# Second mixing's queries, keys and values in a two-layer graph network: straight-line steps, three pairs in flight, two banks for the sums

## The chip, the cores and the metric

The kernel runs on one core of a Trainium2 chip. The metric is the device time of one execution in microseconds (us). A core has TensorE (PE, with weight loads shown as PEld), VectorE (DVE), ScalarE (ACT), GpSimd (POOL) and SyncE (SP). Each engine works through its own queue in program order, and engines wait for each other through semaphores. A difference of under about 0.3% of this kernel's time can't be told from none.

## The reference

Two layers of graph attention, a mixing and a mixture of experts over 3125 nodes of width 256, all in float32. The change lies in the mixing of the second layer, cut here to what matters:

```python
qkv = x @ W_qkv + b_qkv                      # x: normalized rows, 3125 x 256
q, k, v = jnp.split(qkv, 3, axis=2)
q = q - mean(q);  k = k - mean(k)            # over the 256 columns
q2 = q * q;  k2 = k * k
k2 = l2_normalize(k2 / (sum(k2) + 1e-7), axis=nodes)
q2 = l2_normalize(q2 / (sum(q2) + 1e-7), axis=columns)
kv = k2.T @ v                                # 256 x 256, over all nodes
t2 = (q2 @ kv) / sqrt(nodes)
return (v + t2) @ W_out + b_out
```

## The kernel before

The program is a row of stages, one `Room` each (its buffers and semaphores; at its end the semaphores are cleared and all engines meet at a barrier). The stage of this change is `mix1_keys` (L2907): it makes q, k and v for all nodes, keeps q and v on chip, and sums kv and the keys' squares. Before it runs `node_pass` of the last graph layer (lines from L2615 to L2874, tiles `np_...`), after it `mix1_out` (tiles `mo_...`), and then `normalize` (L885).

The 3125 nodes are 26 tiles of 128, taken as 13 pairs. One pair n goes through these steps:

- ACT copies the pair's rows to `un` (L2950), PE transposes them into the bank `pt` (`turn_pair`, L2002), ACT evicts to `xt` (L2947).
- PE projects: `pqk` in two banks, `pv` in one (L2990).
- DVE `centre`: adds the bias from the banks into `qk` (L3020, two instructions) and `v` (L3022), sums rows (L3024) and makes the negative mean (L3025).
- ACT squares the centred q and k with their row sums (L2956) and copies v out (L2960).
- DVE `scale`: three small instructions (L3043 to L3047) and one large one (L3048) give the normalized q and k.
- ACT squares k once more for the columns' norms (L2964), sums q's squares (L2967) and takes the root (L2970).
- PE multiplies k by v into the bank `pkv` (L2999) and sums k's squares into `pcs` (L3001).
- DVE `keep` writes q (L3030 to L3032); DVE `add` adds the banks to `kvm` and `colsq` (L3037, L3038).

What sets the order: `pair_steps` (L129) runs a step body in a hardware loop of two pairs a turn, with a few steps written out at either end. In step n, PE does the transposes of pair n + 1, the projection of pair n and then the multiplication of pair n - 1; DVE does `centre(n)`, `keep(n - 1)`, `add(n - 2)`, `scale(n)`; ACT does the eviction of pair n + 1, the copy of pair n + 2 and all its work for pair n. `qk`, `v`, `k2` and `xt` have two buffers each. `pt`, `pqk`, `pv`, `pkv` and `pcs` have one each, so the multiplication of pair n - 1 waits (through `kv_added`) until `add(n - 2)` has read the bank. The class `Marks` (L143) gives each semaphore a credit of 2 in a block of its own ahead of the stage, so that waits in a loop can be written for a variable n. ACT and PE start after the weights and the bias have landed (`loaded`).

Of the kernel before, what the change touches and what calls it, by code (L numbers as in the profile page):

```python
# [22 lines left out]
ALU = mybir.AluOpType  # L23
ACT = mybir.ActivationFunctionType
AX = mybir.AxisListType.X
ds = bass.ds
# [2880 lines left out]
def mix1_keys(nc, g, a):  # L2907


    with Room(nc, "mk") as r:  # L2910
        w = r.sbuf("w", [P, KD, 3 * D])
        bias = r.sbuf("bias", [P, 3 * D])
        un = r.sbuf("un", [P, 2, D])
        xt = r.sbuf("xt", [P, 2, KD, PW])
        qk = r.sbuf("qk", [P, 2, 2, 2, D])
        v = r.sbuf("v", [P, 2, 2, D])
        k2 = r.sbuf("k2", [P, 2, 2, D])
        junk = r.sbuf("junk", [P, 2, D])
        st = r.sbuf("st", [P, 4, 2, 2])
# [8 lines left out]
        m = Marks(nc, r, ("copied", "turned", "xt_ready", "projected", "v_ready", "centred", "squared", "k_ready", "k2_ready", "multiplied",  # L2928
                          "q_squared", "q_rooted", "kept", "q_kept", "kv_added"))
        chain = r.sems("step", 16)  # L2930


        with nc.Block() as block:
# [6 lines left out]

            @block.scalar
            def _(act):
                def step(n, slot):
                    if exists(n, 1, PAIRS):
                        m.done(act, "turned", n + 1)
                        m.done(act, "projected", n + 1, 2)
                        act.activation(xt[:, 1 - slot, :, :], pt[:, :, :], ACT.Copy).then_inc(m["xt_ready"], 1)  # L2947
                    if exists(n, 2, PAIRS):
                        m.done(act, "turned", n + 2, 1)
                        act.activation(un[:, :, :], rows_of(g.u, n + 2), ACT.Copy).then_inc(m["copied"], 1)  # L2950
                    if exists(n, 0, PAIRS):

                        m.done(act, "centred", n)
                        for t in range(2):
                            for j in range(2):
                                ins = act.activation(qk[:, slot, t, j, :], qk[:, slot, t, j, :], ACT.Square, bias=st[:, 2, t, j:j + 1],  # L2956
                                                     accum_out=st[:, 3, t, j:j + 1])
                        ins.then_inc(m["squared"], 1)
                        m.done(act, "v_ready", n)
                        act.activation(rows_of(g.v, n), v[:, slot, :, :], ACT.Copy).then_inc(m["kept"], 1)  # L2960

                        m.done(act, "k_ready", n)
                        m.done(act, "multiplied", n, 2)
                        act.activation(k2[:, slot, :, :], qk[:, slot, :, 1, :], ACT.Square).then_inc(m["k2_ready"], 1)  # L2964
                        m.done(act, "q_rooted", n, 1)
                        for t in range(2):
                            ins = act.activation(junk[:, t, :], qk[:, slot, t, 0, :], ACT.Square, accum_out=qn[:, slot, 0, t:t + 1])  # L2967
                        ins.then_inc(m["q_squared"], 1)
                        m.done(act, "q_squared", n)
                        act.activation(qn[:, slot, 1, :], qn[:, slot, 0, :], ACT.Sqrt).then_inc(m["q_rooted"], 1)  # L2970

                act.wait_ge(loaded, 32)
                pair_steps(act, step, 2, 0)
# [3 lines left out]
            @block.tensor  # L2977
            def _(pe):
                def step(n, slot):
                    if exists(n, 1, PAIRS):  # L2980
                        m.done(pe, "copied", n + 1)
                        m.done(pe, "xt_ready", n)
                        turn_pair(pe, g, pt, un).then_inc(m["turned"], 1)
                    if exists(n, 0, PAIRS):
                        m.done(pe, "xt_ready", n)
                        m.done(pe, "v_ready", n, 1)
                        for t in range(2):
                            for dst, c in ((pqk[t][:, :, :], slice(0, 2 * D)), (pv[:, t, :], slice(2 * D, 3 * D))):
                                for k in range(KD):
                                    mm = pe.matmul(dst, xt[:, slot, k, t * P:(t + 1) * P], w[:, k, c], start=(k == 0), stop=(k == KD - 1))  # L2990
                        mm.then_inc(m["projected"], 1)
                    if exists(n, -1, PAIRS):
                        other = 1 - slot
                        m.done(pe, "k_ready", n, 1)
                        m.done(pe, "k2_ready", n, 1)
                        m.done(pe, "kv_added", n, 2)
                        for c in range(KD):
                            for t in range(2):
                                pe.matmul(pkv[:, c, :], qk[:, other, t, 1, c * P:(c + 1) * P], v[:, other, t, :], start=(t == 0), stop=(t == 1))  # L2999
                            for t in range(2):  # L3000
                                mm = pe.matmul(pcs[:, c:c + 1], k2[:, other, t, c * P:(c + 1) * P], g.ones[:, 0:1], start=(t == 0), stop=(t == 1))  # L3001
                        mm.then_inc(m["multiplied"], 1)

                pe.wait_ge(loaded, 32)
                pair_steps(pe, step, 1, 1)

            @block.vector
            def _(dve):
                full = [P, 2, 2, D]
                s, rs, cent, sq = (st[:, j, :, :] for j in range(4))  # L3010

                def centre(n, slot):
                    link = Chain(dve, chain[0:2], n + 1)
                    m.done(dve, "projected", n)

                    m.done(dve, "multiplied", n, 2)
                    m.done(dve, "kept", n, 2)
                    m.done(dve, "q_kept", n, 2)
                    for t in range(2):
                        ins = dve.tensor_tensor(qk[:, slot, t, :, :], pqk[t][:, :, :], bias[:, 0:2 * D].rearrange("p (a b) -> p a b", a=2), ALU.add)  # L3020
                    ins.then_inc(chain[8], 1)
                    dve.tensor_tensor(v[:, slot, :, :], pv[:, :, :], over(bias[:, 2 * D:3 * D], 1, [P, 2, D]), ALU.add).then_inc(m["v_ready"], 1)  # L3022
                    dve.wait_ge(chain[8], n + 1)
                    link(dve.tensor_reduce(s, qk[:, slot, :, :, :], AX, ALU.add))  # L3024
                    dve.tensor_scalar(cent, s, -1.0 / D, None, ALU.mult).then_inc(m["centred"], 1)  # L3025

                def keep(n, slot):
                    link = Chain(dve, chain[2:4], n + 1)
                    m.done(dve, "q_rooted", n)
                    link(dve.tensor_scalar(qn[:, slot, 1, :], qn[:, slot, 1, :], 1e-12, None, ALU.max))  # L3030
                    link(dve.reciprocal(qn[:, slot, 1, :], qn[:, slot, 1, :]))
                    dve.tensor_tensor(rows_of(g.q, n), qk[:, slot, :, 0, :], over(qn[:, slot, 1, :], 2, [P, 2, D]), ALU.mult).then_inc(m["q_kept"], 1)  # L3032

                def add(n):
                    m.done(dve, "multiplied", n)
                    m.done(dve, "kv_added", n, 1)
                    dve.tensor_tensor(g.kvm[:, :, :], g.kvm[:, :, :], pkv[:, :, :], ALU.add)  # L3037
                    dve.tensor_tensor(colsq[:, :], colsq[:, :], pcs[:, :], ALU.add).then_inc(m["kv_added"], 1)  # L3038

                def scale(n, slot):  # L3040
                    link = Chain(dve, chain[4:7], n + 1)
                    m.done(dve, "squared", n)
                    link(dve.tensor_scalar(s, sq, 1e-7, None, ALU.add))  # L3043
                    link(dve.reciprocal(rs, s))

                    valid = g.valid[:, 2 * n:2 * n + 2] if isinstance(n, int) else g.valid[:, ds(n * 2, 2)]
                    link(dve.tensor_tensor(rs[:, :, 1], rs[:, :, 1], valid, ALU.mult))  # L3047
                    dve.tensor_tensor(qk[:, slot, :, :, :], qk[:, slot, :, :, :], over(rs, 3, full), ALU.mult).then_inc(m["k_ready"], 1)  # L3048

                def step(n, slot):  # L3050
                    if exists(n, 0, PAIRS):
                        centre(n, slot)
                    if exists(n, -1, PAIRS):
                        keep(n - 1, 1 - slot)
                    if exists(n, -2, PAIRS):
                        add(n - 2)
# [487 lines left out]
```

## Time and profile before

| | us |
|---|---|
| median of 3 runs | 6554.75 (6537.32 to 6557.75) |
| time of the profiled execution | 6537.67 |
| its span in the trace | 6535.9 |
| from the last instruction of the stage ahead (ends 5920.94) to the stage's last (ends 6147.47) | 226.5 |

Over the whole span PE is busy 73%, DVE 71%, ACT 53% and POOL 50%. These shares mix many stages; the stage of the change is 3.5% of the span, and in it POOL does nothing and DMA only loads the weights at its start. In a timeline row the columns are: start in us, busy us of the merged group, engine, line, operation, written tile <- read tiles, shape, count, and in brackets the idle time of the engine before it with what ended it. In a row of windows they are: the window, its length, busy us and instruction count of PE, PEld, DVE, ACT and POOL, the granted TensorE clock as a share of 2.4 GHz (0.50 is 1.2 GHz), the DMA share and GB/s.

### The profile page before, as it was taken

How to read it: one execution, taken by the hardware profiler on the slowest of the kernel's cores; microseconds unless marked ns; L12 is line 12 of the kernel's file. 1: busy time of each engine (PE TensorE's matmuls, PEld its weight loads, DVE VectorE, ACT ScalarE, POOL GpSimd, SP SyncE). 2: the span in 40 equal slices, each digit the busy share in tenths (PEclk: the TensorE clock that was granted, in tenths of full speed). 3: DMA queues.
4: the chain of work that ended last, by engine and by line, in shares of the span. 5: the costliest groups of instructions: out<-in, count | busy, mean ns of one | idle time of the engine just before them, and what ended most of it. 6: DMA issues, size and time to landing. Idle time of an engine off the chain costs nothing. (4 is left out here: it accounts for less than half of the span.)

```text
span 6535.9 us, 99912 instructions
## 1 busy us (share of the span) xinstructions
PE 4792.2 (73%) x19239; PEld 3544.4 (54%) x19239; DVE 4619.3 (71%) x7803; ACT 3457.7 (53%) x11445; POOL 3245.4 (50%) x3615
## 2 busy tenths in 40 slices
PE   0126546999922997788888779999778999976747
PEld 0114444556612885566666556666546666654536
DVE  5842796676744433599999569999659999954444
ACT  0012562333311332388888449999728999943223
POOL 0137775555521110477777557777647777740000
PEclk9997776898966998899999889999989999998779
DMA  2112214888821100499999559999748999940000
GB/s 81 52 42 73 61 30 135 250 250 239 262 83 51 49 2 15 159 278 280 280 281 285 146 181 273 274 275 274 213 117 262 275 275 274 274 107 8 3 16 20
DMA packets 772648, 1062.53 MB, mean 163 GB/s; under 512 B 162417, under 2 KB 617446, under 8 KB 772222
## 3 DMA queue, kind: packets, MB, share of 16 engines
q1 hardware_dynamic: 590050, 615.65, 29.3%
q0 software_dynamic: 129056, 389.87, 22.8%
q10 hardware_dynamic: 53312, 54.60, 2.4%
q14 instruction: 166, 1.36, 0.1%
q8 instruction: 64, 1.05, 0.1%
HBM read 720.59 MB, written 337.54 MB: 162 GB/s over the span
## 5 line engine op out<-in xcount | busy, mean ns | idle before, releaser
L2372 POOL DMA_INDIRECT at_kv<-kvrows,at_pick x1176 | 1141.0, 970 | 658.1 <-issue 322.4
L2441 ACT ACTIVATE at_kv<-at_kv,at_att 128x64 f32<-128x64 f32 x4704 | 1238.0, 336 | 7.4 <-DVE at_att L2523 7.4
L2422 PE MATMUL at_pm<-at_wv,at_same 128*128 128x256 f32 x4704 | 1211.4, 380 | 0.0
L2420 PE MATMUL at_pm<-at_kv,at_same 128*128 128x320 f32 x2352 | 876.5, 454 | 246.8 <-ACT at_new L2461 225.8
L2488 DVE TENSOR_TENSOR at_qk<-at_pq,at_kv 128x1536 f32<-128x1536 f32 x588 | 1030.2, 1752 | 26.9 <-PE at_pq L2409 26.3
L2494 DVE TENSOR_REDUCE at_own<-at_qk 128x24 f32<-128x1536 f32 x588 | 1032.3, 1756 | 10.3
L2422 PEld LDWEIGHTS at_pm<-at_wv,at_same 128*128 128x128 f32 x4704 | 897.2, 191 | 249.5 <-issue 3.0
L2441 ACT ACTIVATE at_wv<-at_kv,at_att 128x64 f32<-128x64 f32 x3528 | 955.5, 335 | 0.0
L2409 PE MATMUL at_pq<-at_qw,at_here 128*128 128x256 f32 x2352 | 628.0, 391 | 138.4 <-DMA at_qw<-places 111.3
L2420 PEld LDWEIGHTS at_pm<-at_kv,at_same 128*128 128x128 f32 x2352 | 401.5, 190 | 493.2 <-issue 258.5
L2384 POOL TENSOR_TENSOR at_wv<-at_kv,at_att 128x512 f32<-128x512 f32 x588 | 620.0, 1054 | 0.0
L2409 PEld LDWEIGHTS at_pq<-at_qw,at_here 128*128 128x128 f32 x2352 | 449.9, 194 | 232.0 <-issue 164.9
L963 POOL DMA_INDIRECT first_rec<-recs,first_o_pick x392 | 394.5, 1006 | 150.2 <-issue 120.5
L2461 ACT ACTIVATE at_new<-at_pm 128x640 f32<-128x640 f32 x588 | 402.7, 685 | 117.9 <-DMA o_sums<-at_new 107.1
L1699 ACT ACTIVATE ga_enc<-ga_penc 128x512 f32<-128x512 f32 x196 | 117.0, 597 | 414.2 <-PE ga_penc L1630 411.7
L1610 POOL DMA_INDIRECT g_u<-table,ga_ids x200 | 215.2, 1076 | 180.7 <-DMA ga_ids<-first_o_pick 97.8
L1640 PE MATMUL ga_pq<-g_ut,ga_here 128*128 128x264 f32 x784 | 248.7, 446 | 67.0 <-issue 45.8
L1610 POOL DMA_INDIRECT g_ut<-table,ga_ids x192 | 206.0, 1073 | 166.1 <-DMA ga_ids<-first_o_pick 93.4
L2382 POOL TENSOR_TENSOR at_wv<-at_kv,at_att 128x128 f32<-128x128 f32 x588 | 241.2, 410 | 42.0 <-DVE at_att L2523 30.5
L1666 PE MATMUL ga_pm<-ga_prod,g_u 128*128 128x272 f32 x784 | 248.5, 443 | 6.7 <-ACT ga_new L1694 5.1
L1630 PE MATMUL ga_penc<-ga_ew,ga_attr 33*128 33x256 f32 x784 | 248.9, 442 | 0.4 <-DVE ga_attr L1770 0.4
L2193 ACT ACTIVATE ex_h<-ex_p,ex_b 128x256 f32<-128x256 f32 x312 | 128.6, 466 | 224.0 <-PE ex_p L2125 224.0
(661 smaller groups left out, 8043.7 us busy)
## 6 DMA issues: line engine op xcount, KB each, us to landing
o_sums<-at_new SPq DMA_DIRECT2D x588, 320.0 KB
at_qw<-places SPq DMA_DIRECT2D x1176, 128.0 KB
o_sums<-ga_new ACTq DMA_DIRECT2D x196, 272.0 KB
g_ut<-places SPq DMA_DIRECT2D x392, 132.0 KB
at_here<-masks SPq DMA_DIRECT2D x196, 256.0 KB, 4.0
ga_spread<-o_ranks SPq DMA_DIRECT2D x98, 256.0 KB
at_spread<-o_ranks SPq DMA_DIRECT2D x98, 256.0 KB, 4.9
masks<-at_here SPq DMA_DIRECT2D x98, 256.0 KB, 5.1
```

Of the source, the lines that this page charges most:

```text
L963: pool.indirect_dma_start(out=g.rec[:, t, :], out_offset=None, in_=g.recs[:, :], in_offset=bass.IndirectOffsetOnAxis(ap=g.o0.pick[:, t:t + ...
L1610: pool.indirect_dma_start(out=srow(c)[:, t, :], out_offset=None, in_=g.table0[:, :], in_offset=bass.IndirectOffsetOnAxis(ap=ids[:, s, k:k ...
L1630: mm = pe.matmul(penc[:, t, :], attr[:, s, :], ew[:, (b + ENC) % GP * 2 + t, :], start=True, stop=True)
L2372: pool.indirect_dma_start(out=kv[:, c, t, 0:KV], out_offset=None, in_=g.kvrows[:, :], in_offset=bass.IndirectOffsetOnAxis(ap=pick[:, c // ...
L2384: pool.tensor_tensor(wv[:, c % 4, :, 1, :].rearrange("p t (s d) -> p t s d", d=DG), over(kv[:, c, :, (2 * G1 - 1) * DG:2 * G1 * DG], 2, [P ...
L2409: mm = pe.matmul(pq[c % 2][:, t, :], here[:, c // 2, k * P:(k + 1) * P], qw[:, c % 4, t, :], start=True, stop=True)
L2420: pe.matmul(p[:, 0:SUM1], picks, kv[:, c, t, 2 * G1 * DG:KV + D], start=True, stop=False)
L2422: mm = pe.matmul(p[:, DG:SUM1], picks, wv[:, c % 4, t, h, :], start=False, stop=(h == G1 - 2))
L2441: ins = act.activation(made, kv[:, c, t, (G1 + h) * DG:(G1 + h + 1) * DG], ACT.Copy, scale=att[:, c // 2 % 2, k, h:h + 1])
L2461: act.activation(new[:, c, :, :], pm[c][:, :, 0:SUM1], ACT.Copy).then_inc(e["kept"], 1)
L2488: dve.tensor_tensor(qk[:, b % 2, :, :, :, :], over(qs, 3, [P, 2, HG, G1, DG]), over(ks, 2, [P, 2, HG, G1, DG]), ALU.mult).then_inc(e["pair ...
L2494: dve.tensor_reduce(sc[:, b // 2 % 2, b % 2 * 8:b % 2 * 8 + 8, 0:G1], qk[:, b % 2, :, :, :, :].rearrange("p t h k d -> p (t h) k d"), AX, ...
```

## The change

- The hardware loop is gone: all 13 pairs' steps stand one after another in the program, waits are written with constants, `Marks` and its credit block are gone (a wait for a pair below 0 is left out), and 16 step semaphores become 3.
- `turn` transposes straight from the rows `g.u`; the ACT copies to `un` and the mark `copied` go.
- PE in step n: `turn(n + 1)`, `project(n)`, `multiply(n - 2)` (was n - 1). `pkv` and `pcs` have two banks each, so `multiply(n)` waits for `add(n - 2)`, not `add(n - 1)`.
- DVE in step n: `keep(n - 2)`, `scale(n - 1)`, `centre(n)`, `add(n - 3)`. ACT in step n: `take(n + 1)` (the eviction), `norm(n - 1)`, `square(n)`.
- `qk` and `v` have three buffers, `st` two. `project(n)` waits for `qk_ready(n - 1)` and `v_ready(n - 1)`.
- PE turns the first pair, and ACT evicts it, without waiting for `loaded`.

The core of the diff; the arithmetic of each instruction stays as it was:

```diff
-        un = r.sbuf("un", [P, 2, D])
-        qk = r.sbuf("qk", [P, 2, 2, 2, D])
-        v = r.sbuf("v", [P, 2, 2, D])
+        qk = r.sbuf("qk", [P, 3, 2, 2, D])
+        v = r.sbuf("v", [P, 3, 2, D])
...
-        pkv = r.psum("pkv", [P, KD, D])
-        pcs = r.psum("pcs", [P, KD])
+        pkv = [r.psum(f"pkv{s}", [P, KD, D]) for s in range(2)]
+        pcs = [r.psum(f"pcs{s}", [P, KD]) for s in range(2)]
...
+                def turn(n):
+                    done(pe, "xt_ready", n - 1)
...
+                            mm = pe.transpose(pt[:, k, t * P:(t + 1) * P], g.u[:, 2 * n + t, k * P:(k + 1) * P], g.ident[:, :])
...
+                def project(n):
+                    done(pe, "xt_ready", n)
+                    done(pe, "qk_ready", n - 1)
+                    done(pe, "v_ready", n - 1)
...
+                def multiply(n):
+                    done(pe, "k_ready", n)
+                    done(pe, "k2_ready", n)
+                    done(pe, "kv_added", n - 2)
...
+                turn(0)
+                pe.wait_ge(loaded, 32)
+                for n in range(PAIRS + 2):
+                    if within(n + 1):
+                        turn(n + 1)
+                    if within(n):
+                        project(n)
+                    if within(n - 2):
+                        multiply(n - 2)
...
+                def take(n):
+                    done(act, "turned", n)
+                    done(act, "projected", n - 2)
...
+                def norm(n):
+                    done(act, "k_ready", n)
+                    done(act, "multiplied", n - 2)
...
+                take(0)
+                for n in range(PAIRS + 1):
+                    if within(n + 1):
+                        take(n + 1)
+                    if within(n - 1):
+                        norm(n - 1)
+                    if within(n):
+                        square(n)
...
+                def centre(n):
+                    done(dve, "projected", n)
+                    done(dve, "multiplied", n - 3)
+                    done(dve, "kept", n - 3)
+                    done(dve, "q_kept", n - 3)
...
-                pair_steps(dve, step, 0, 2)
+                for n in range(PAIRS + 3):
+                    if within(n - 2):
+                        keep(n - 2)
+                    if within(n - 1):
+                        scale(n - 1)
+                    if within(n):
+                        centre(n)
+                    if within(n - 3):
+                        add(n - 3)
```

## Rows read from the trace of the kernel before

**Rows 1.** Windows: the whole stage, then 17 us near its start.
```profile
5921.00:6150.00 229.00, 153.82 (x468) 105.87 (x468) 86.68 (x188) 70.30 (x223) 0.00 (x0) 0.73 0.02 5
5940.00:5957.00 17.00, 14.19 (x56) 8.86 (x54) 10.94 (x22) 9.80 (x33) 0.00 (x0) 1.00 0.01 1
```
**Rows 2.** Waits of the stage: who waited for whom, us in total, times, longest.
```profile
DVE mk_qk L3020 <- PE mk_pv L2990: 101.0, 12, 11.0
...
PE mk_pkv L2999 <- DVE mk_colsq L3038: 58.5, 12, 5.3
```
**Rows 3.** Timeline of DVE: the starts of `centre` for pairs 0, 1, 2 and 12.
```profile
5940.14 1.29 DVE L3020 TENSOR_TENSOR mk_qk<-mk_pqk,mk_bias 128x512 f32<-128x512 f32 x2 [16.47 <-issue]
5947.61 1.29 DVE L3020 TENSOR_TENSOR mk_qk<-mk_pqk,mk_bias 128x512 f32<-128x512 f32 x2 [0.27 <-PE mk_pv L2990]
5956.82 1.29 DVE L3020 TENSOR_TENSOR mk_qk<-mk_pqk,mk_bias 128x512 f32<-128x512 f32 x2 [2.01 <-PE mk_pv L2990]
...
6128.60 1.29 DVE L3020 TENSOR_TENSOR mk_qk<-mk_pqk,mk_bias 128x512 f32<-128x512 f32 x2 [9.81 <-PE mk_pv L2990]
```
**Rows 4.** Timeline, one step in the middle of the loop.
```profile
6026.28 1.29 DVE L3020 TENSOR_TENSOR mk_qk<-mk_pqk,mk_bias 128x512 f32<-128x512 f32 x2 [10.85 <-PE mk_pv L2990]
...
6031.38 2.07 PE L2999 MATMUL mk_pkv<-mk_v,mk_qk 128*128 128x256 f32 x4 [5.33 <-DVE mk_colsq L3038]
...
6036.68 1.88 PE L2990 MATMUL mk_pqk<-mk_w,mk_xt 128*128 128x512 f32 x4
```
**Rows 5.** Timeline of PE near the stage's start: multiplication, transposes, two half projections.
```profile
5948.18 1.10 PE L2999 MATMUL mk_pkv<-mk_v,mk_qk 128*128 128x256 f32 x4 [0.61 <-issue]
...
5950.79 0.63 PE L2002 MATMUL mk_pt<-g_ident,mk_un 128*128 128x128 f32 x4
...
5951.26 1.88 PE L2990 MATMUL mk_pqk<-mk_w,mk_xt 128*128 128x512 f32 x4
...
5953.84 1.88 PE L2990 MATMUL mk_pqk<-mk_w,mk_xt 128*128 128x512 f32 x4
```
**Rows 6.** Timeline of PE in the loop: multiplication, then the transposes.
```profile
6047.17 2.05 PE L2999 MATMUL mk_pkv<-mk_v,mk_qk 128*128 128x256 f32 x4 [5.17 <-DVE mk_colsq L3038]
...
6052.29 1.09 PE L2002 MATMUL mk_pt<-g_ident,mk_un 128*128 128x128 f32 x4
```
**Rows 7.** Timeline of the stage's end: last pair's second square, its multiplication, its sums.
```profile
6135.84 0.63 ACT L2964 ACTIVATE mk_k<-mk_qk 128x512 f32<-128x512 f32 x1 [1.38 <-DVE mk_qk L3048]
...
6139.81 2.04 PE L2999 MATMUL mk_pkv<-mk_v,mk_qk 128*128 128x256 f32 x4 [0.94 <-DVE mk_colsq L3038]
...
6145.10 0.69 DVE L3037 TENSOR_TENSOR m_kvm<-m_kvm,mk_pkv 128x512 f32<-128x512 f32 x1 [5.43 <-PE mk_pcs L3001]
```
**Rows 8.** Timeline of the stage's head, from the last instruction of the stage ahead.
```profile
5920.25 0.69 DVE L2874 TENSOR_TENSOR g_x<-g_x,np_o 128x512 f32<-128x512 f32 x1
...
5923.18 0.48 DVE L3060 MEMSET m_kvm<- 128x512 f32 x1 [2.24 <-PEq L116]
...
5928.45 0.63 ACT L2950 ACTIVATE mk_un<-g_u 128x512 f32<-128x512 f32 x1 [11.85 <-DMA mk_bias<-in_mb_dram]
...
5932.37 3.62 PE L2990 MATMUL mk_pqk<-mk_w,mk_xt 128*128 128x512 f32 x4
...
5942.17 1.96 PE L2990 MATMUL mk_pqk<-mk_w,mk_xt 128*128 128x512 f32 x4 [1.79 <-DVE mk_v L3022]
```
**Rows 9.** Timeline: first instruction of `normalize`, a stage without a credit block.
```profile
6216.89 7.09 DVE L885 TENSOR_REDUCE norm_st<-g_x 128x26 f32<-128x6656 f32 x1 [1.15 <-PEq L83]
```
**Rows 10.** Windows: `node_pass`, already straight-line, and `mix1_out`, a loop.
```profile
5820.00:5900.00 80.00, 77.92 (x371) 58.20 (x371) 62.17 (x125) 38.74 (x108) 21.27 (x22) 1.00 0.19 47
...
6160.00:6210.00 50.00, 48.71 (x269) 42.82 (x268) 28.63 (x43) 12.35 (x22) 0.00 (x0) 1.00 0.00 0
```
**Rows 11.** Timeline of PE in `node_pass`: transposes from the rows themselves, and a gap.
```profile
5861.88 0.60 PE L2707 MATMUL np_pt<-g_ident,g_ut 128*128 128x128 f32 x4
...
5866.12 1.97 PE L2732 MATMUL np_pb<-np_w,np_h 128*128 128x256 f32 x8 [0.46 <-DVEq L2872]
```

More of the change, by code:

```diff
@@ L2924, in mix1_keys, with done @@
         pv = r.psum("pv", [P, 2, D])
-        pkv = r.psum("pkv", [P, KD, D])
-        pcs = r.psum("pcs", [P, KD])
+        pkv = [r.psum(f"pkv{s}", [P, KD, D]) for s in range(2)]
+        pcs = [r.psum(f"pcs{s}", [P, KD]) for s in range(2)]
         loaded, zeroed, last, rooted, asked = (r.sem(n) for n in ("loaded", "zeroed", "last", "rooted", "asked"))
-        m = Marks(nc, r, ("copied", "turned", "xt_ready", "projected", "v_ready", "centred", "squared", "k_ready", "k2_ready", "multiplied",
-                          "q_squared", "q_rooted", "kept", "q_kept", "kv_added"))
-        chain = r.sems("step", 16)
+        m = {n: r.sem(n) for n in ("turned", "xt_ready", "projected", "qk_ready", "v_ready", "centred", "squared", "k_ready", "k2_ready", "multiplied",
+                                   "q_squared", "q_rooted", "kept", "q_kept", "kv_added")}
+        step_c, step_s, step_k = (r.sem(n) for n in ("step_c", "step_s", "step_k"))
+        def done(eng, name, n):
+            if n >= 0:
+                eng.wait_ge(m[name], n + 1)
+        within = lambda n: 0 <= n < PAIRS
         with nc.Block() as block:
@@ L2941, in _ @@
             @block.scalar
             def _(act):
[L2943 to L2970, printed above, removed]
@@ L2972, in _, with square @@
-                act.wait_ge(loaded, 32)
-                pair_steps(act, step, 2, 0)
+                def take(n):
+                    done(act, "turned", n)
+                    done(act, "projected", n - 2)
+                    act.activation(xt[:, n % 2, :, :], pt[:, :, :], ACT.Copy).then_inc(m["xt_ready"], 1)
+                def square(n):
+                    done(act, "centred", n)
+                    for t in range(2):
+                        for j in range(2):
+                            ins = act.activation(qk[:, n % 3, t, j, :], qk[:, n % 3, t, j, :], ACT.Square, bias=st[:, n % 2, 2, t, j:j + 1],
+                                                 accum_out=st[:, n % 2, 3, t, j:j + 1])
+                    ins.then_inc(m["squared"], 1)
+                    done(act, "v_ready", n)
+                    act.activation(g.v[:, 2 * n:2 * n + 2, :], v[:, n % 3, :, :], ACT.Copy).then_inc(m["kept"], 1)
@@ new lines, in norm @@
+                def norm(n):
+                    done(act, "k_ready", n)
+                    done(act, "multiplied", n - 2)
+                    act.activation(k2[:, n % 2, :, :], qk[:, n % 3, :, 1, :], ACT.Square).then_inc(m["k2_ready"], 1)
+                    done(act, "q_squared", n - 1)
+                    for t in range(2):
+                        ins = act.activation(junk[:, t, :], qk[:, n % 3, t, 0, :], ACT.Square, accum_out=qn[:, n % 2, 0, t:t + 1])
+                    ins.then_inc(m["q_squared"], 1)
+                    done(act, "q_squared", n)
+                    act.activation(qn[:, n % 2, 1, :], qn[:, n % 2, 0, :], ACT.Sqrt).then_inc(m["q_rooted"], 1)
@@ L2974, in _ @@
+                take(0)
[6 more added lines that the diff above has]
+                        square(n)
                 act.wait_ge(asked, 1)
                 act.activation(colsq[:, :], colsq[:, :], ACT.Sqrt).then_inc(rooted, 1)
[L2977 to L3005, printed above, removed]
@@ L3007, in _ @@
             @block.vector
             def _(dve):
[L3009 to L3018, printed above, removed]
-                    for t in range(2):
[L3020 to L3032, printed above, removed]
-                def add(n):
[L3035 to L3056, printed above, removed]
-                    if exists(n, 0, PAIRS):
-                        scale(n, slot)
+                def centre(n):
[3 more added lines that the diff above has]
+                    done(dve, "q_kept", n - 3)
+                    for t in range(2):
+                        ins = dve.tensor_tensor(qk[:, n % 3, t, :, :], pqk[t][:, :, :], bias[:, 0:2 * D].rearrange("p (a b) -> p a b", a=2), ALU.add)
+                    ins.then_inc(m["qk_ready"], 1)
+                    dve.tensor_tensor(v[:, n % 3, :, :], pv[:, :, :], over(bias[:, 2 * D:3 * D], 1, [P, 2, D]), ALU.add).then_inc(m["v_ready"], 1)
+                    done(dve, "qk_ready", n)
+                    dve.tensor_reduce(st[:, n % 2, 0, :, :], qk[:, n % 3, :, :, :], AX, ALU.add).then_inc(step_c, 1)
+                    dve.wait_ge(step_c, n + 1)
+                    dve.tensor_scalar(st[:, n % 2, 2, :, :], st[:, n % 2, 0, :, :], -1.0 / D, None, ALU.mult).then_inc(m["centred"], 1)
@@ new lines, in scale @@
+                def scale(n):
+                    s, rs, sq = (st[:, n % 2, j, :, :] for j in (0, 1, 3))
+                    done(dve, "squared", n)
+                    dve.tensor_scalar(s, sq, 1e-7, None, ALU.add).then_inc(step_s, 1)
+                    dve.wait_ge(step_s, 3 * n + 1)
+                    dve.reciprocal(rs, s).then_inc(step_s, 1)
+                    dve.wait_ge(step_s, 3 * n + 2)
+                    dve.tensor_tensor(rs[:, :, 1], rs[:, :, 1], g.valid[:, 2 * n:2 * n + 2], ALU.mult).then_inc(step_s, 1)
+                    dve.wait_ge(step_s, 3 * n + 3)
+                    dve.tensor_tensor(qk[:, n % 3, :, :, :], qk[:, n % 3, :, :, :], over(rs, 3, [P, 2, 2, D]), ALU.mult).then_inc(m["k_ready"], 1)
@@ new lines, in keep @@
+                def keep(n):
+                    done(dve, "q_rooted", n)
+                    dve.tensor_scalar(qn[:, n % 2, 1, :], qn[:, n % 2, 1, :], 1e-12, None, ALU.max).then_inc(step_k, 1)
+                    dve.wait_ge(step_k, 2 * n + 1)
+                    dve.reciprocal(qn[:, n % 2, 1, :], qn[:, n % 2, 1, :]).then_inc(step_k, 1)
+                    dve.wait_ge(step_k, 2 * n + 2)
+                    dve.tensor_tensor(g.q[:, 2 * n:2 * n + 2, :], qk[:, n % 3, :, 0, :], over(qn[:, n % 2, 1, :], 2, [P, 2, D]), ALU.mult).then_inc(m["q_kept"], 1)
@@ L3060, in _ @@
+                def add(n):
+                    done(dve, "multiplied", n)
+                    done(dve, "kv_added", n - 1)
+                    dve.tensor_tensor(g.kvm[:, :, :], g.kvm[:, :, :], pkv[n % 2][:, :, :], ALU.add)
+                    dve.tensor_tensor(colsq[:, :], colsq[:, :], pcs[n % 2][:, :], ALU.add).then_inc(m["kv_added"], 1)
                 dve.memset(g.kvm[:, :, :], 0.0)
@@ L3063, in _ @@
                 dve.wait_ge(loaded, 32)
-                pair_steps(dve, step, 0, 2)
-                dve.wait_ge(m["kv_added"], PAIRS + 2)
+                for n in range(PAIRS + 3):
[7 more added lines that the diff above has]
+                        add(n - 3)
+                done(dve, "kv_added", PAIRS - 1)
                 dve.sem_inc(asked)
```

18 lines of the change are left out of this document (17 added, 1 removed).

## The prediction

> **What bounds the kernel now.** The stage is read first by its window, then by its waits, then by one step of its timeline. The window [rows 1] shows PE busy 153.8 of 229 us, at a mean granted clock of 0.73; DVE is busy 86.7 us, or 6.7 a pair, and ACT 70.3, or 5.4 a pair. No engine is full, so the bound is a chain. The waits name it [rows 2]: DVE's `centre` waits 101.0 us for the projection, and PE's multiplication 58.5 us for DVE's sums. These are two halves of one ring. In a step of the loop [rows 4], `centre`, `keep` and `add` take 5.10 us (6026.28 to 6031.38), the multiplication and the transposes 5.30 (to 6036.68), and the projection fills the rest up to the next `centre`. PE stands idle 5.33 us ahead of the multiplication, because the one bank of sums is not read yet; DVE stands idle 10.85 us, because the projection is queued behind that multiplication. Pairs 2 to 12 come every 17.18 us (5956.82 to 6128.60, ten steps [rows 3]).
>
> The idle time costs twice. Near the start the granted clock is 1.00, the full 2.4 GHz [rows 1], and the multiplication takes 2.61 us, from its start to that of the transposes behind it [rows 5]. In the loop, right after 5.17 us of idle, it takes 5.12 us (6047.17 to 6052.29 [rows 6]), 1.96 times as long: the clock is then at its lower level of 1.2 GHz, and rises again only during the projection.
>
> **The change, part by part.**
>
> *PE's work in a step.* At the full clock: multiplication 2.61, transposes 0.47 (5950.79 to 5951.26), half a projection 2.58 (5951.26 to 5953.84), so 5.16 for all of it [rows 5]. The sum is 8.24 us. PE's instructions stay the same in number and shape; transposing straight from the rows costs 0.60 us busy for four [rows 11] against 0.63 from the copy [rows 5]: nothing.
>
> *Does PE wait in the new order?* Take T as the end of projection n, and a step of 8.24. (a) `project(n + 1)` needs `pqk` and `pv` read. DVE begins 0.25 us after the projection, and three adds end some 1.9 us later (1.29 for two, 0.6 for the third): T + 2.2. PE has `multiply(n - 2)` and `turn(n + 2)` ahead of it, until T + 3.08. Hidden, with 0.9 to spare. The added wait on `qk_ready` costs nothing, since `v_ready` follows it on the same engine. (b) DVE must be free at T. From a `centre` to the end of its `scale`, with ACT's squares between, it is 7.24 us (6128.60 to ACT's next square at 6135.84 [rows 3, 7]); `add` and `keep` lie inside it as before, in the time of ACT's squares. So DVE's ring is about 7.3 us, 0.9 under PE's. (c) `multiply(n - 2)` needs k's square of pair n - 2, which is done 7.24 + 0.63 = 7.87 us after that pair's `centre`: one whole step before PE comes to it. (d) `add(n - 4)` is queued behind `centre(n - 1)` on DVE and ends about T - 4. (e) `norm(n - 1)` stands ahead of `square(n)` on ACT, but it can start when `scale(n - 1)` ends, which is before `centre(n)`, and its 1.7 us or so end inside that `centre`. ACT has 5.4 - 0.6 = 4.8 us a step, as the copy of 0.63 [rows 8] goes. So what is late next is PE itself, and the other engines wait for it.
>
> *What the clock will be.* Two stages of this trace have PE as full as that, and both show 1.00: `node_pass`, already straight-line, with PE busy 77.9 of 80 us, and `mix1_out` with 48.7 of 50 [rows 10]. The former also has repeated gaps of 0.46 us [rows 11]. I take 1.00.
>
> *The steps.* Ten steps from pair 2 on take 10 x 8.24, less 0.47 for the last, which has no pair left to transpose: 81.9 against 171.8, a gain of 89.9 us. The two first steps have no multiplication to hide the adds behind. From pair 0 to 1 stays 7.47 (5940.14 to 5947.61 [rows 3]); from 1 to 2 becomes the same 7.47 for 9.21: 1.7 gained.
>
> *Head.* The credit block goes. Between two stages DVE stands 2.24 us here [rows 8], and 1.15 us ahead of a stage without such a block [rows 9]: between 0 and 1.1 gained, I take 1.0, the row of like kind. The loads land that much earlier. From landing to the first projection it was 3.92 us (5928.45 to 5932.37 [rows 8]): copy, transposes, eviction, copy, transposes. Now only the transposes of pair 1 are left, at the lower clock 0.47 x 1.96 = 0.9. Gain 3.0. Head: 4.0.
>
> *Tail.* From the last `centre` to the stage's end it was 18.87 us (6128.60 to 6147.47 [rows 3] and the table), since two multiplications followed each other through one bank. Now: 7.87 to the last square; the last multiplication to its `add`, which was 5.29 us (6139.81 to 6145.10 [rows 7]), or 2.9 at the full clock; and the end of 2.37 (6145.10 to 6147.47). PE idles some 3 us before it, between 1.79 us, after which the full clock still held [rows 8, 1], and 5.17, after which it did not [rows 6]. So 13.1 or 15.5; I take the middle, 14.3. Gain 4.5.
>
> *Straight-line code.* PE's program for the stage grows from 7 written steps to 15. No row shows a price: `node_pass` runs so with 97% of PE busy [rows 10]. Loops' register waits go. Bounds: -2 to +3 us for the stage; I take 0.
>
> *Sum.* 89.9 + 1.7 + 4.0 + 4.5 = 100.1 us. Later stages move earlier as they are. The profiled execution becomes 6537.67 - 100.1 = 6437.6. The median of the runs lies 17.1 above that execution, so the forecast for a median is 6554.75 - 100 = 6455.
>
> **The rivals.**
>
> *The projection's banks stay single.* The wait for the sums goes, and the wait for `centre`'s adds comes instead, because DVE comes late to it: the ring of projection, adds, squares and scale would then set the pace. Against it: 0.9 us of slack at both places. Its price is read from the one step before in which the queues met at the full clock, 9.21 us (5947.61 to 5956.82 [rows 3]): ten times 0.97 more, 6465.
>
> *The clock does not hold.* The mean granted clock stays at the old stage's 0.73 [rows 1]: 8.24 / 0.73 = 11.3 us a step, 31 us lost, 6486. If it stays at the lower level all through, 16.2 us a step, 80 us lost, 6535. Against it: rows 10. The Trainium skill's "TensorE: Matmul & The Clock Gate", section "A second HAM failure mode: psum-queue depth-cycling", says that cycling through PSUM banks each iteration can leave PE idle in small pieces often enough that its clock swings between its two levels. By that rule two banks for the sums would bring the first of these times; the trace of `node_pass` does not bear it out, with 0.46 us gaps at a granted clock of 1.00.
>
> *The steps run one after another, slower than before.* If a wait closes a ring through all three pairs (PE's queue holds `project(n + 1)` behind a `multiply(n - 2)` that waits for ACT, whose queue holds that square behind an eviction waiting for PE), a step is 7.87 to the second square, 5.3 for the multiplication and 10.1 for the projection, both at the lower clock: 23.3, or 6.1 more than before, ten times, less the 10 of head, first steps and tail: 6606. It turns slower from a step of 18.2 us on. Against it: (c) and (e), where each wait asks for something a step old.
>
> **How the numbers follow.** Forecast 0.80, by itself 6433 to 6466. Single banks 0.07. The clock swinging 0.06, low all through 0.03. Slower 0.03, with 0.01 left over. The range goes from 6433 (the lowest run less the full-clock tail and the code's gain: 6537 - 104) to 6486, the swinging clock. All but the last of these end over 0.3% (20 us, about what a measurement can tell from no change) under 6555, save the low clock at 6535, which is on that edge: faster 0.93, same 0.04, slower 0.03.
>
> **What would show it.** Right: starts of `centre` 8.2 to 8.4 us apart from pair 2 on; PE idle under 0.3 us ahead of each multiplication and projection; granted clock over 0.95 from pair 1 to pair 11; DVE waiting for the projection about 1 us a step; stage of 125 to 130 us. Wrong: PE idle ahead of `project` with `centre`'s adds named as the cause (first rival), steps over 9 us with PE busy throughout at a clock under 0.9 (second), multiplications waiting for ACT (third). A step of 8.24 depends on the full clock most of all.

## The result, and the profile after

The kernel after takes 6442.56 us (median of 4 runs, 6440.42 to 6458.17) and the kernel before 6548.51 us beside it: a ratio of 0.9844, with a 95% interval of 0.982 to 0.9868. The forecast was 6455 us, in a range of 6433 to 6486. The profiled execution took 6441.05 us.

In its trace the stage begins at 5926.61, with the end of the last instruction of the stage ahead, and ends at 6051.67: 125.1 us where it was 226.5, a gain of 101.5. The span fell a little less, by 96.6 us from 6535.9 to 6439.3, since the stage began 5.7 us later: the stages ahead, which the change does not touch, took that much longer in this execution.

| us | before | after | after, second profile |
|---|---|---|---|
| stage | 226.5 | 125.1 | 125.0 |
| head, up to the first `centre` | 19.20 | 13.67 | 15.55 |
| pair 0 to 1, 1 to 2 | 7.47, 9.21 | 7.47, 7.47 | 7.47, 7.47 |
| pair 2 to 12, ten steps | 171.78 | 81.31 | 81.31 |
| tail, from the last `centre` | 18.87 | 15.14 | 13.17 |

First the windows, which answer to [rows 1]: the stage, then 90 us of it. Columns as there: the window, its length, busy us of PE, PEld, DVE, ACT and POOL, the granted clock, the DMA share and GB/s.

```profile
5922.00:6052.00 130.00, 114.04 (x476) 81.19 (x476) 88.92 (x192) 61.90 (x210) 0.00 (x0) 0.95 0.03 10
5940.00:6030.00 90.00, 86.63 (x374) 60.88 (x373) 69.94 (x148) 51.77 (x176) 0.00 (x0) 1.00 0.00 1
```

PE is busy 86.6 of 90 us at a clock of 1.00 (2.4 GHz), where the stage before had a mean of 0.73. The instructions of DVE and ACT have the durations they had.

The waits of the stage answer to [rows 2]: who waited for whom, us in total, times, longest.

```profile
DVE mk_qk L3030 <- PE mk_pv L2959: 21.9, 13, 12.0
...
PE mk_pqk L2959 <- DVE mk_v L3032: 3.4, 2, 1.7
```

Of the 21.9 us for which `centre` still waits, 12.0 are the one wait at the start of the stage, which the 101.0 us of before leave out (there the profile names no engine as the cause of that wait, 16.47 us [rows 3]). Like for like it is 9.9 us for 101.0. PE's 58.5 us for the read of the bank are down to a single wait of 1.55 us in the tail. The 3.4 us are the two first steps, which have no multiplication to work on meanwhile.

The starts of `centre` for pairs 0, 1, 2, 3 and 12, from DVE's timeline, answer to [rows 3].

```profile
5940.28 1.29 DVE L3030 TENSOR_TENSOR mk_qk<-mk_pqk,mk_bias 128x512 f32<-128x512 f32 x2 [12.04 <-PE mk_pv L2959]
5947.75 1.29 DVE L3030 TENSOR_TENSOR mk_qk<-mk_pqk,mk_bias 128x512 f32<-128x512 f32 x2 [0.27 <-PE mk_pv L2959]
5955.22 1.29 DVE L3030 TENSOR_TENSOR mk_qk<-mk_pqk,mk_bias 128x512 f32<-128x512 f32 x2 [0.27 <-PE mk_pv L2959]
5963.39 1.29 DVE L3030 TENSOR_TENSOR mk_qk<-mk_pqk,mk_bias 128x512 f32<-128x512 f32 x2 [0.97 <-PE mk_pv L2959]
...
6036.53 1.29 DVE L3030 TENSOR_TENSOR mk_qk<-mk_pqk,mk_bias 128x512 f32<-128x512 f32 x2 [0.58 <-PE mk_pv L2959]
```

From pair 2 on a step takes 8.17 us, nine times over, and 7.78 for the last, which has no transposes. DVE waits 0.97 us in each. PE's part of one such step answers to [rows 5]: multiplication, transposes, projection, and the next multiplication.

```profile
5963.19 1.03 PE L2968 MATMUL mk_pkv<-mk_v,mk_qk 128*128 128x256 f32 x4
...
5965.72 0.64 PE L2949 MATMUL mk_pt<-g_ident,g_u 128*128 128x128 f32 x4
5966.20 1.88 PE L2959 MATMUL mk_pqk<-mk_w,mk_xt 128*128 128x512 f32 x4
...
5971.36 1.03 PE L2968 MATMUL mk_pkv<-mk_v,mk_qk 128*128 128x256 f32 x4
```

No bracket stands in them: PE goes from one to the next without a pause. 2.53 + 0.48 + 5.16 = 8.17 us, so the step is now PE's own work.

### The profile page after: what moved, and what is told of

Same layout as the page of the kernel before. It is cut to its first block and busy times, and to the rows that moved or that the text cites. A ratio compares the mean times of both kernels' runs of the same rounds, so it can differ in the third digit from the quotient of the medians.

```text
span 6439.3 us, 99725 instructions
## 1 busy us (share of the span) xinstructions
PE 4763.5 (74%) x19239; PEld 3525.9 (55%) x19239; DVE 4616.9 (72%) x7803; ACT 3448.9 (54%) x11432; POOL 3246.6 (50%) x3615
```

## The experiments

Two theories of the old step of 17.18 us stood against each other, and both say that the kernel after has removed its cause. By the first, the wait itself cost the time. By the second, half of it was the clock, which falls through the idle time and so makes the work beside it slower. A further question was which part of the change the gain hangs on: the second bank, the third pair, the copy left out, or the code written out.

**Two banks alone, in the loop of the kernel before.** The loop, the credit block, the copy and two pairs at work stay.

```diff
-        pkv = r.psum("pkv", [P, KD, D])
-        pcs = r.psum("pcs", [P, KD])
+        pkv = [r.psum(f"pkv{s}", [P, KD, D]) for s in range(2)]
+        pcs = [r.psum(f"pcs{s}", [P, KD]) for s in range(2)]
...
-                    m.done(pe, "kv_added", n, 2)
+                    m.done(pe, "kv_added", n, 3)
```

> The kernel before with one part of the change alone: two banks for the sums, chosen by the loop's slot, so that the multiplication of a pair waits for the sums of the pair two behind. The hardware loop, two pairs at work, the copy of the rows and the order of all engines stay. Theory (the one bank of sums closed the ring, and the ring's idle time lowered the clock; the loop, the third pair and the copy hardly matter): PE finds the second square of pair n-1 ready 7.87 + 0.25 = 8.1 us after the end of projection n-1, just when it has ended projection n, so steps of 8.2 to 8.6 us from pair 2 on at a granted clock of 1.00; stage 131 to 138 us for 226.5; about 6443 to 6465. Rival (without the third pair PE runs into the square it needs, or the loop's register waits cost): steps over 10 us, stage over 150 us, over 6475.

Measured: 6455.03 us (median of 4, 6447.07 to 6468.61), a ratio of 0.9859 (0.9842 to 0.9875); stage 134.9 us. Its steps from pair 2 on alternate between 7.97 and 8.97 us, 8.47 for two taken together. One window of its loop, and PE's waits for a square from 5960 to 6035:

```profile
5950.00:6040.00 90.00, 88.36 (x385) 62.11 (x386) 69.00 (x150) 56.85 (x185) 0.00 (x0) 1.00 0.00 0
```
```profile
PE mk_pkv L2999 <- ACT mk_k L2964: 1.6, 5, 0.4
```

The two banks alone bring 91.6 of the 101.5 us of stage. Of the other 9.9, the head gives 5.5 (19.13 to 13.67 us), and the twelve steps 4.5 (100.74 to 96.25). Of these, 1.7 are the second step and 2.8 the ten behind it, in which every second multiplication comes some 0.35 us ahead of the square it needs. The tail gives nothing (15.04 and 15.14).

**One bank again, with all else as in the kernel after.** This undoes one part alone.

```diff
-        pkv = [r.psum(f"pkv{s}", [P, KD, D]) for s in range(2)]
-        pcs = [r.psum(f"pcs{s}", [P, KD]) for s in range(2)]
+        pkv = [r.psum("pkv", [P, KD, D])] * 2
+        pcs = [r.psum("pcs", [P, KD])] * 2
...
-                    done(pe, "kv_added", n - 2)
+                    done(pe, "kv_added", n - 1)
```

> The changed kernel with one bank for the sums again (the multiplication of a pair waits for the sums of the pair one behind); all else stays. Theory, waiting: these sums stand behind centre(n) on DVE, so PE idles from the end of projection n for 0.25 + 3.2 + 0.85 = 4.2 us; with the clock at 1.00 a step is 8.17 + 4.2 = 12.4 us and the stage 167 us. Theory with the clock: after 4.2 us idle the clock is at its lower level for the multiplication (5.1 for 2.5) and part of the projection (7 for 5.2), and a step is 16 to 17.5 us, the stage 205 to 220 us, nearly the time of before. Rival (straight-line code and the third pair bring the gain, not the second bank): steps stay under 9 us.

Measured: 6526.76 us (one run), stage 213.2 us, steps from pair 3 on of 15.8 at first and then 16.7 to 17.1. A window of the steps; the wait behind it; and PE's timeline of one step:

```profile
5963.00:6110.00 147.00, 111.27 (x310) 75.68 (x311) 57.85 (x125) 41.88 (x143) 0.00 (x0) 0.70 0.00 0
```
```profile
PE mk_pkv L2968 <- DVE mk_colsq L3061: 36.6, 9, 4.1
```
```profile
6032.61 2.04 PE L2968 MATMUL mk_pkv<-mk_v,mk_qk 128*128 128x256 f32 x4 [4.07 <-DVE mk_colsq L3061]
...
6037.72 1.09 PE L2949 MATMUL mk_pt<-g_ident,g_u 128*128 128x128 f32 x4
6038.61 3.52 PE L2959 MATMUL mk_pqk<-mk_w,mk_xt 128*128 128x512 f32 x4
```

A step close to the old one is back, in straight-line code and with three pairs at work. PE idles 4.07 us a step. Had that been all, the step would be 8.17 + 4.07 = 12.2 us. The multiplication also takes 5.11 us for 2.53 (6032.61 to 6037.72), the transposes 0.89 for 0.48 and the first half of `pqk` 3.52 for 1.88, at a mean clock of 0.70. A step is 17.02 us here (6028.59 to 6045.61 from `centre` to `centre`), so of the 8.85 us that it costs more, 4.07 are idle time. The rest, 4.8, is the clock, but for some 0.2 us that the restart behind a pause costs (11.14 less 8.17 and 2.73, in the run with `add` in the middle, below). The theory of the clock holds.

**One bank, but `add(n - 3)` ahead of `centre(n)` on DVE.** The edit above, and this:

```diff
+                    if within(n - 3):
+                        add(n - 3)
                     if within(n):
                         centre(n)
-                    if within(n - 3):
-                        add(n - 3)
```

> As with one bank, but DVE adds the sums of pair n-3 ahead of centre(n) and not behind it. Theory (it is not the number of banks but where the sums stand in DVE's queue): the sums are read before projection n ends, PE does not wait, and the step is the larger of PE's 8.17 and DVE's ring of 7.24 + 0.25 + 0.8 = 8.3 us: 8.2 to 8.6, stage 125 to 131 us. Rival (one bank cannot do it, since the sums and the next multiplication must take turns): steps of 11 us or more, stage over 150 us.

Measured: 6449.94 us (one run), steps of 8.17 and 8.29 in turn, stage 131.9 us. A step in the timeline, DVE's and PE's rows in order of time:

```profile
5989.07 0.68 DVE L3060 TENSOR_TENSOR m_kvm<-m_kvm,mk_pkv 128x512 f32<-128x512 f32 x1
...
5990.04 1.03 PE L2968 MATMUL mk_pkv<-mk_v,mk_qk 128*128 128x256 f32 x4
...
5990.24 1.29 DVE L3030 TENSOR_TENSOR mk_qk<-mk_pqk,mk_bias 128x512 f32<-128x512 f32 x2 [0.42 <-PE mk_pv L2959]
```

The bank is read in the time in which DVE would wait for the projection, and the multiplication finds it free. The steps are as good as with two banks. So what cost the time was not one bank as such, but that its read stood behind a `centre` that waits for a projection queued ahead of the next multiplication. The stage is 6.9 us longer than after's, a little outside what was expected: 6.1 of that is the tail (21.3 us), where the last two multiplications still take turns on the one bank, after 5.14 us of idle time and at a mean clock of 0.53.

**Two pairs at work, two banks.** `multiply(n - 1)` and `add(n - 2)` in step n.

```diff
-                    if within(n - 2):
-                        multiply(n - 2)
+                    if within(n - 1):
+                        multiply(n - 1)
...
-                    if within(n - 3):
-                        add(n - 3)
+                    if within(n - 2):
+                        add(n - 2)
```

> The changed kernel with the multiplication of pair n-1, not n-2, behind projection n, and the sums of pair n-2 behind centre(n): two pairs at work in a step. Theory (the third pair only gives slack): the second square of pair n-1 is ready 8.1 us after the end of projection n-1, PE ends projection n after 8.17: steps of 8.2 to 8.5 us, stage 124 to 130 us, the end of the stage 1 to 3 us shorter since one multiplication less is left over. Rival (the third pair is what hides the chain): PE waits for ACT's square in each step, steps over 9.5 us, stage over 140 us.

Measured: 6457.7 us (one run), steps of 8.17 and 8.24 in turn, stage 127.6 us. PE's first multiplication, then the ends of the second step and of the first steady one, from DVE's timeline:

```profile
5961.81 1.10 PE L2968 MATMUL mk_pkv<-mk_v,mk_qk 128*128 128x256 f32 x4 [0.57 <-ACT mk_k L3003]
...
5970.26 1.29 DVE L3030 TENSOR_TENSOR mk_qk<-mk_pqk,mk_bias 128x512 f32<-128x512 f32 x2 [1.79 <-PE mk_pv L2959]
5978.43 1.29 DVE L3030 TENSOR_TENSOR mk_qk<-mk_pqk,mk_bias 128x512 f32<-128x512 f32 x2 [0.97 <-PE mk_pv L2959]
```

The third pair is worth some 0.04 us a step and 1.5 us once: the second step is 8.99 us (from 5961.27) for 7.47, since the first multiplication comes a step earlier, has 0.57 us to wait for its square, and 2.53 us of work where PE would else wait 1.63 us for `centre`'s adds. The shorter end that was expected did not show: the tail is 15.63 us.

**One bank, `add(n - 3)` in the middle of `centre(n)`.** This makes a shorter idle time than the second experiment, to see how much of it the clock bears. `add` goes behind the three adds of `centre` that read the projection's banks, ahead of its row sums.

```diff
                     dve.tensor_tensor(v[:, n % 3, :, :], pv[:, :, :], over(bias[:, 2 * D:3 * D], 1, [P, 2, D]), ALU.add).then_inc(m["v_ready"], 1)
+                    between()
                     done(dve, "qk_ready", n)
```

> One bank for the sums again, but DVE reads it in the middle of centre(n), after the three adds and ahead of the row sums. PE's idle time in each step falls from the 4.05 us of the run with one bank by the row sums and the mean, 1.33 us, to 2.7 us. It tells what idle time alone costs from what the clock adds. If 2.7 us once a step leaves the clock at its upper level: steps of 8.17 + 2.7 = 10.9 us, stage 150 to 156 us. If the clock falls as after 4.05 us: multiplication 5.1, transposes 0.9, projection about 7, and 2.7 to 3: steps of 15.3 to 16 us, stage 195 to 205 us.

Measured: 6500.76 us (one run), stage 181.0 us, one step of 11.14 us and then 14.48 and 12.82 in turn. PE's timeline from the step of 11.14 us on, then windows of that step, of the whole, of PE's resuming, and of 1 us a little later:

```profile
5970.17 1.10 PE L2968 MATMUL mk_pkv<-mk_v,mk_qk 128*128 128x256 f32 x4 [2.73 <-DVE mk_colsq L3062]
...
5995.80 1.77 PE L2968 MATMUL mk_pkv<-mk_v,mk_qk 128*128 128x256 f32 x4 [2.73 <-DVE mk_colsq L3062]
...
6000.55 1.88 PE L2959 MATMUL mk_pqk<-mk_w,mk_xt 128*128 128x512 f32 x4
...
6008.61 1.10 PE L2968 MATMUL mk_pkv<-mk_v,mk_qk 128*128 128x256 f32 x4 [2.73 <-DVE mk_colsq L3062]
...
6013.52 3.40 PE L2959 MATMUL mk_pqk<-mk_w,mk_xt 128*128 128x512 f32 x4
```
```profile
5966.00:5982.00 16.00, 10.54 (x45) 7.18 (x44) 10.39 (x21) 6.33 (x22) 0.00 (x0) 1.00 0.00 1
5990.00:6080.00 90.00, 70.89 (x236) 48.52 (x234) 43.78 (x94) 29.33 (x101) 0.00 (x0) 0.82 0.00 1
6008.00:6009.00 1.00, 0.39 (x2) 0.40 (x3) 1.00 (x3) 0.00 (x0) 0.00 (x0) 1.00 0.00 0
6010.00:6011.00 1.00, 1.00 (x3) 0.89 (x4) 0.76 (x2) 1.00 (x5) 0.00 (x0) 0.50 0.00 0
```

The idle time is 2.73 us each step, as small as was meant. Behind the first such pause, at 5970.17, the clock stays at 1.00, and the step shows what idle time alone costs: 11.14 us, where 8.17 + 2.73 = 10.9 was expected. Neither theory gave the steps behind it. Against 11.14 the clock costs 1.7 us more in one step and 3.3 in the next. At 6008.61 PE resumes at a clock of 1.00; from 6010 on it is 0.50, with PE at work, and the first half of `pqk` still takes 3.40 us. In the step before, the clock was back by then (1.88 us). So the first pause of 2.73 us left the clock as it was, and each one in the steps behind it lost it, for a longer and a shorter stretch in turn.

**The copy put back.** ACT copies each pair's rows to `un` again, and the transposes read it.

```diff
+                def copy(n):
+                    done(act, "turned", n - 1)
+                    act.activation(un[:, :, :], g.u[:, 2 * n:2 * n + 2, :], ACT.Copy).then_inc(m["copied"], 1)
...
                         take(n + 1)
+                    if within(n + 2):
+                        copy(n + 2)
```

> The changed kernel with ACT's copy of the rows put back ahead of the transposes, one buffer, one copy a pair. Theory (ACT has 4.8 of 8.17 us to do, so 0.62 more hides): steps stay at 8.17 to 8.25 us, stage 124 to 128 us. Rival (the copy delays ACT's eviction or squares, and PE waits): steps over 8.5 us, stage over 130 us.

Measured: 6430.93 us (one run), steps of 8.17, stage 124.8 us. The copy, 0.61 us a step, lies in ACT's spare time. Nor does it show in the head, 15.41 us beside 15.55 in the second profile of after (in both the first half of `pqk` takes 3.62 us): here the copies of the first pairs no longer wait for the loads. Of the copy's part in the old head it was that wait, and not the copy, that cost.

**PE relieved: POOL adds up the squares.** With the step now PE's own work, this takes some of it away. Of each pair, the four multiplications of k's squares with ones go; POOL adds the pairs' squares to one tile, and PE sums that once at the end.

```diff
-                        for t in range(2):
-                            mm = pe.matmul(pcs[n % 2][:, c:c + 1], k2[:, n % 2, t, c * P:(c + 1) * P], g.ones[:, 0:1], start=(t == 0), stop=(t == 1))
...
+            @block.gpsimd
+            def _(pool):
+                pool.wait_ge(zeroed, 1)
+                for n in range(PAIRS):
+                    done(pool, "k2_ready", n)
+                    done(pool, "k2_added", n - 1)
+                    pool.tensor_tensor(acc[:, :, :], acc[:, :, :], k2[:, n % 2, :, :], ALU.add).then_inc(m["k2_added"], 1)
```

> A version beyond both: GpSimd, idle in this stage, adds the keys' squares of all pairs into one buffer, and TensorE sums it over the nodes once at the end, so that 8 of 16 matrix instructions of each multiplication go (those with one column). Theory (PE's own work sets the step): the step falls by what they take, 0.7 to 0.8 us, until DVE's ring of 7.24 + 0.25 bounds it: 7.4 to 7.6 us, stage 115 to 119 us, 6 to 10 us under the changed kernel, which is about 0.1% and may not show in the whole time. Rival (GpSimd's adds slow DVE down, or ACT waits for them): DVE's instructions longer than before, steps of 8.1 us or more, stage 124 us or more.

Measured: 6442.65 us (median of 4, 6427.9 to 6453.4), a ratio to the kernel before of 0.9836 (0.9814 to 0.9858); stage 117.5 us, all twelve steps 7.47 us. One step in the timeline, rows of all engines in order of time:

```profile
5988.39 1.29 DVE L3041 TENSOR_TENSOR mk_qk<-mk_pqk,mk_bias 128x512 f32<-128x512 f32 x2 [0.27 <-PE mk_pv L2960]
...
5988.86 1.27 POOL L2992 TENSOR_TENSOR mk_acc<-mk_acc,mk_k 128x512 f32<-128x512 f32 x1 [6.20 <-ACT mk_k L3014]
...
5989.60 0.68 DVE L3043 TENSOR_TENSOR mk_v<-mk_pv,mk_bias 128x512 f32<-128x512 f32 x1
...
5990.42 1.95 PE L2960 MATMUL mk_pqk<-mk_w,mk_xt 128*128 128x512 f32 x4
...
5995.86 1.29 DVE L3041 TENSOR_TENSOR mk_qk<-mk_pqk,mk_bias 128x512 f32<-128x512 f32 x2 [0.27 <-PE mk_pv L2960]
```

PE's work falls below the ring of the first rival, and that ring sets the pace: `centre`'s adds end at 5990.28 (5989.60 + 0.68), the projection starts 0.14 later, and the next `centre` 5.44 after that. 1.89 + 0.14 + 5.44 = 7.47 us. POOL's add takes 1.27 us, and DVE's instructions beside it keep their durations. The stage is 7.5 us shorter than after's; in the whole, 7.5 of 6443 us is less than the runs can tell, and the two medians are 6442.65 and 6443.98.

**The kernel after once more**, beside it:

> The changed kernel as it is, beside the others on one chip: stage 125 us, steps 8.17 us, a time within 0.3% of 6443.

Measured: 6443.98 us (median of 4, 6437.61 to 6444.5), a ratio of 0.9838 (0.9822 to 0.9855), and the second profile of the table above. The steps are the same to the hundredth. Head and tail are not: the head took 1.9 us more, and the tail 2.0 less.

## Why the prediction was right, point by point

**The bound and the clock: right.** The step was predicted at 8.24 us and is 8.17; ten steps at 81.9 and are 81.31; a clock of 1.00, and it is. The gain of 89.9 there came out as 90.5. That the idle time costs twice, which the prediction read from [rows 5, 6], is shown by the run with one bank. In the trace of before itself the clock's share is a little under half: over the ten steps PE idles 52.5 of the 90.5 us ahead of its multiplications, and 38.0 are left for slower work and some 2 us of restarts. One reading was too simple: that the clock rises again only during the projection. In three of the ten steps it is back before it, in [rows 4] among them, where the multiplication and the transposes take 5.30 us and the first half of `pqk` 1.88.

**The multiplication, mis-sized by 0.08.** 2.61 was read from a multiplication with 0.61 us of idle ahead of it [rows 5]. Without that pause it is 2.53. The first group behind a pause shows the same in the kernel after: a first half of `pqk` takes 1.95 us, and 1.88 without.

**(a) and (b), the slack of 0.9: right.** DVE waits 0.97 us for the projection in each step. PE waits for `centre`'s adds in the two first steps alone, 7.47 us each, as predicted.

**The first rival, wrongly priced.** Its step was put at 9.21, the step from pair 1 to 2 before [rows 3], as one in which the queues met. What that row holds is something else: it comes back with 9.21 where two banks stand in the old loop, and with 8.99 where two pairs are at work, and is gone where the first multiplication comes a step later. That step holds the first multiplication, which comes some 0.6 us too early for its square. With two pairs at work the profile names the square as what ended 0.57 us of idle. Before, it names nothing for the 0.61 us [rows 5], but ACT's square ended at 5948.08 (5947.45 + 0.63), 0.10 us ahead of the multiplication:

```profile
5947.45 0.63 ACT L2964 ACTIVATE mk_k<-mk_qk 128x512 f32<-128x512 f32 x1 [1.46 <-DVE mk_qk L3048]
```

The rival's ring, laid bare by the run with POOL, is 7.47, under PE's 8.17: the rival could not have cost anything here.

**Head: 4.0 predicted; 5.5 and 3.7 in the two profiles.** These rows answer to [rows 8]: the end of the stage ahead, the first instruction, the transposes that wait for the loads, the projection.

```profile
5925.92 0.69 DVE L2874 TENSOR_TENSOR g_x<-g_x,np_o 128x512 f32<-128x512 f32 x1
...
5927.75 0.48 DVE L3063 MEMSET m_kvm<- 128x512 f32 x1 [1.14 <-PEq L83]
...
5932.91 1.12 PE L2949 MATMUL mk_pt<-g_ident,g_u 128*128 128x128 f32 x4 [4.67 <-DMA mk_bias<-in_mb_dram]
5933.82 2.87 PE L2959 MATMUL mk_pqk<-mk_w,mk_xt 128*128 128x512 f32 x4
```

Both terms hold: 1.14 us between the stages for 2.24, so 1.1 for 1.0; and 0.91 from landing to projection for 3.92, so 3.0 for 3.0. What was not in the sum is when the clock rises: the first half of `pqk` takes 2.87 us here, and 3.62 in the second profile, as before [rows 8].

**Tail: 14.3 taken, between 13.1 and 15.5; 15.14 and 13.17 measured.** The two ends were worked out from two levels of the clock, and the same program shows both. First a window from the kernel after, near the start of its last multiplication, then one around the last multiplication in the second profile.

```profile
6042.00:6045.00 3.00, 3.00 (x11) 2.64 (x11) 2.28 (x6) 1.62 (x6) 0.00 (x0) 0.50 0.00 0
```
```profile
6047.00:6050.00 3.00, 1.77 (x13) 1.56 (x11) 1.93 (x4) 1.63 (x6) 0.00 (x0) 1.00 0.00 0
```

The middle was taken, and neither execution took it. A wait had been missed: the last multiplication but one waits for `add(9)`, which stands behind the last `centre` on DVE, with no projection ahead of it any more. Here are PE's multiplications of pairs 11 and 12 in the kernel after, then in the second profile.

```profile
6040.55 1.10 PE L2968 MATMUL mk_pkv<-mk_v,mk_qk 128*128 128x256 f32 x4 [1.55 <-DVE mk_colsq L3061]
...
6044.64 2.05 PE L2968 MATMUL mk_pkv<-mk_v,mk_qk 128*128 128x256 f32 x4
```
```profile
6045.03 1.10 PE L2968 MATMUL mk_pkv<-mk_v,mk_qk 128*128 128x256 f32 x4 [1.55 <-DVE mk_colsq L3061]
...
6049.02 1.10 PE L2968 MATMUL mk_pkv<-mk_v,mk_qk 128*128 128x256 f32 x4 [1.23 <-DVE mk_colsq L3061]
```

The idle time predicted as one of some 3 us is 1.55 and then 1.23, or 1.55 and then none where the multiplication between them is slow. The last multiplication starts 8.1 and 8.0 us behind the last `centre`, where 7.87 was predicted from the last square alone, so that the missed wait costs almost nothing by itself. The number of 14.3 is right only as a middle of two levels of the clock, and the idle time that was to choose between them was misjudged.

**Straight-line code and the copy, at nothing: right.** The longer code shows no cost anywhere: PE's rows follow each other without a pause. Between the steps of the loop with two banks and after's lie 4.5 us, 1.7 of them the second step. The other 2.8, over ten steps, are what the loop may have cost at most, and in PE's rows they stand at the late squares alone; whether the loop's own instructions make those late, or the order of the engines' work, no run tells apart. The copy put back leaves the step at 8.17.

**The second rival's swinging clock: did not come about.** Two banks in turn run at 1.00 over 90 us, and PE's rows show no idle pieces in the steps. The Trainium skill's "TensorE: Matmul & The Clock Gate" ("A second HAM failure mode: psum-queue depth-cycling") tells of a swinging clock where bank cycling leaves PE idle in small pieces, so it is not refuted here: the pieces are missing. What this kernel lost its clock to was one long idle time in each step, of 5.2 to 5.3 us.

**The sum.** 100.1 predicted; 1.74 + 90.47 + 5.53 + 3.73 = 101.5 measured in the first profile, 1.74 + 90.47 + 3.65 + 5.70 = 101.6 in the second. The medians differ by more, 106.0 us, since that of before lies 10.8 us above its profiled execution, and that of after 1.5. The prediction carried 17.1 us of such a distance over from before to after, where it is 15.6 us smaller, and the profiled execution came out 3.5 us above the 6437.6 forecast for it. Together these make the 12 us between the forecast of 6455 and the median of 6442.56. The stage itself was foretold to 1.4 us.

## What to carry to other kernels

When an engine idles in each step, look at what its clock does beside the idle time: in the run with one bank half of a loss of 8.85 us a step was slower work, and the waits alone give only half the price. Ask of a wait for a bank where its reader stands in its queue; moving that one read ahead of an instruction that waits did nearly all that a second bank did. And take durations from rows without idle time ahead of them, and a rival's price from a row whose wait names the rival's own cause.

## What the runs showed of the hardware that was not expected

- The clock falls while PE is already at work again. After 2.73 us of idle it was 1.00 as PE resumed (6008.61) and 0.50 from 6010 on; in after's tail PE resumed at 6040.55, and the windows from 0.5 and from 1 us later on show it going:

```profile
6041.00:6041.50 0.50, 0.50 (x5) 0.42 (x4) 0.41 (x1) 0.50 (x3) 0.00 (x0) 1.00 0.00 0
6041.50:6042.00 0.50, 0.50 (x5) 0.50 (x3) 0.11 (x1) 0.50 (x3) 0.00 (x0) 0.62 0.00 0
```

- The same idle time does not always do the same. 1.74 and 1.63 us in after's first steps left the clock at 1.00; 1.55 us in its tail came before a fall in one profile, and before none in the other. Between these and the 4.07 us that lost it every time, 2.73 us left it at 1.00 once and then lost it for a longer and a shorter stretch in turn. What decides it in one execution stays open.
- POOL added 128x512 values in 1.27 us while DVE's adds out of the banks beside it took 1.29 us (for two) and 0.68 us, as without it.
